# Layer 0 rotary embedding: Q and K projected once, even and odd head dimensions in tiles of their own

## The diff under test

The host orders the columns of Wq and Wk so that the first tile of Q (or K) holds the even dimensions of all heads and the second the odd ones; the swapped copies are gone, from the weights (1280 to 768 columns) and from TensorE's list. The rotation takes its four products per pair of tiles from the two projected banks: even x cos and odd x sin are subtracted, odd x cos and even x sin are added. So a bank is read by two products, and both banks of a pair come free only with the products of the odd tile. The table of cosines and sines is half as large, as both tiles use the same angles. The pair is projected at once, and the times of nearly all items of layer 0 are new, those of batches 0 and 1 too.

```diff
...
@@ -131,36 +131,51 @@
            ([2], [0]), ([2], [3, 1]), ([3], [0]), ([3], [3, 1]), ([2, 3], [2])]
 
 
+AHEAD0 = {
+    ("hi", 0, 0, 0): -0.12, ("hi", 1, 0, 0): -0.317, ("hi", 1, 2, 0): -0.17, ("lo", 0, 2, 0): 0.056, ("park", 1, 0, 0): 0.079,
+    ("park", 1, 3, 0): -0.121, ("qk", 1, 0, 0): 0.031, ("rope", 1, 2, 0): -0.552, ("v", 0, 0, 0): -0.094, ("v", 0, 1, 0): 0.07,
+    ("v_in", 0, 1, 0): 0.058,
+}
+
+
 def front0():
 
 
-    time = {("xt", 1, 0, 0): -8.9, ("stack", 0, 0, 0): -6.52, ("stack", 0, 1, 0): -5.5}
-    for i in range(4):
-        t = -8 + 0.5 * i
-        for j in range(2):
-            time["qk", 0, i, j], time["rope", 0, i, j] = t + 0.2 * j, t + 0.1 + 0.2 * j
-        for kind, late in (("sum", 0.35), ("hi", 0.36), ("rest", 0.85), ("mid", 0.9), ("lo", 0.93), ("park", 0.95)):
-            time[kind, 0, i, 0] = t + late
-        t = (-4.5, -4.0, -3.5, -1.0)[i]
-        for j in range(2):
-            time["qk", 1, i, j], time["rope", 1, i, j] = t + 0.1 + 0.17 * j, t + 0.23 + 0.17 * j
-        for n, kind in enumerate(("sum", "hi", "rest", "mid", "lo", "park")):
-            time[kind, 1, i, 0] = t + 0.46 + 0.09 * n
+    time = {("xt", 1, 0, 0): -8.9, ("stack", 0, 0, 0): -7.25, ("stack", 0, 1, 0): -6.5}
+    for p in range(2):
+        t = -8 + 0.75 * p
+        for n in range(2):
+            time["qk", 0, 2 * p + n, 0] = t + 0.1 * n - 0.15 * p
+            for j in range(2):
+                time["rope", 0, 2 * p + n, j] = t + 0.2 + 0.1 * n + 0.04 * (j if n == 0 else 1 - j)
+            for kind, late in (("sum", 0.36), ("hi", 0.37), ("rest", 0.5), ("mid", 0.52), ("lo", 0.55), ("park", 0.57)):
+                time[kind, 0, 2 * p + n, 0] = t + late + 0.12 * n
+        t = (-4.4, -3.3)[p]
+        for n in range(2):
+            time["qk", 1, 2 * p + n, 0] = t + 0.04 * n
+            for j in range(2):
+                time["rope", 1, 2 * p + n, j] = t + 0.08 + 0.06 * n + 0.03 * (j if n == 0 else 1 - j)
+            for m, kind in enumerate(("sum", "hi", "rest", "mid", "lo", "park")):
+                time[kind, 1, 2 * p + n, 0] = t + 0.21 + 0.3 * n + 0.06 * m
     for i in range(2):
         time["v", 0, i, 0], time["v_in", 0, i, 0] = -4.75 + 0.1 * i, -4.7 + 0.1 * i
+    for item, late in AHEAD0.items():
+        time[item] += late
     return time
 
 
 SHIFTED = {
-    "add": {0: -0.032, 1: -0.093}, "exp": {None: -0.088}, "hi": {0: -0.04, 1: -0.079, 2: 0.027, 3: -0.079},
-    "lo": {0: 0.197, 1: 0.34, 2: 0.033, 3: 0.228}, "logit": {None: 0.02}, "new": {0: -0.174, 1: -0.059},
-    "norm": {0: -0.02, 1: -0.024, 2: 0.006, 3: -0.055}, "o_in": {None: -0.049}, "park": {2: 0.277},
-    "qk": {(0, 0): 0.025, (0, 1): 0.025, (1, 0): 0.025, (1, 1): 0.025, (2, 0): 0.019, (2, 1): 0.08, (3, 0): -0.298, (3, 1): 0.025},
-    "rest": {0: 0.006, 1: 0.109, 2: 0.166, 3: 0.2}, "rope": {(0, 0): -0.084, (0, 1): -0.099, (1, 0): -0.07, (3, 1): -0.103},
-    "split": {None: 0.054}, "stats": {0: -0.063, 1: -0.067}, "sum": {0: -0.183, 1: -0.128, 2: -0.128, 3: -0.128},
-    "turn": {None: 0.078}, "turn_a": {0: 0.097, 1: 0.024}, "turn_o": {0: 0.024, 1: 0.013, 2: 0.014, 3: -0.024},
-    "turn_x": {1: 0.012}, "turned": {None: 0.006}, "v": {0: -0.023, 1: 0.069}, "v_in": {1: 0.029}, "values": {0: 0.037},
-    "x_in": {0: -0.079, 1: -0.063}, "xt": {None: 0.068},
+    "W1": {None: 0.05}, "add": {0: -0.032, 1: -0.093}, "biases": {None: -0.023}, "exp": {None: 0.025}, "fold": {None: -0.129},
+    "fold_in": {None: 0.515}, "g_in": {None: 0.061}, "hi": {0: -0.105, 1: -0.005}, "lo": {0: 0.18, 1: 0.345, 2: 0.141, 3: 0.259},
+    "logit": {None: 0.069}, "mid": {3: -0.026}, "new": {0: -0.174, 1: -0.082}, "norm": {0: -0.047, 1: -0.03, 2: 0.006, 3: -0.055},
+    "norm_g": {None: 0.111}, "o_in": {None: -0.049}, "ones": {None: 0.269}, "out": {0: 0.023},
+    "qk": {(0, 0): 0.034, (1, 0): -0.004, (2, 0): 0.034, (3, 0): 0.004}, "rest": {0: -0.064, 1: 0.283, 2: -0.053, 3: -0.164},
+    "rope": {(0, 0): -0.044, (0, 1): -0.044, (1, 0): 0.034, (1, 1): -0.044, (2, 0): -0.084, (2, 1): -0.044, (3, 0): 0.33, (3, 1): -0.044},
+    "score": {None: 0.021}, "score_in": {None: -0.077}, "send": {None: 0.117}, "split": {None: 0.054}, "squares": {None: -0.116},
+    "stack": {1: 0.034}, "stats": {0: -0.276, 1: -0.203}, "turn": {None: 0.078}, "turn_a": {0: 0.097, 1: 0.024},
+    "turn_g": {None: -0.162}, "turn_o": {0: 0.024, 1: 0.013, 2: 0.014, 3: -0.024}, "turn_x": {1: 0.012}, "turned": {None: 0.006},
+    "v": {0: -0.567, 1: -0.198}, "v_in": {0: -0.46, 1: 0.243}, "values": {0: 0.046, 1: -0.013}, "x": {None: 0.709},
+    "x_in": {0: -0.079, 1: -0.003}, "xt": {None: 0.068},
 }
 
 
@@ -177,14 +192,14 @@
     for b in range(B):
         g0 = NG * b
         at(g0 - 9, "xt", b)
-        for i in range(4):
-            t = g0 - 7 + i
-            for j in range(2):
-                at(t + 0.08 + 0.17 * j, "qk", b, i, j)
-            for j in range(2):
-                at(t + 0.21 + 0.17 * j, "rope", b, i, j)
-            for n, kind in enumerate(("sum", "hi", "rest", "mid", "lo", "park")):
-                at(t + 0.44 + 0.09 * n, kind, b, i)
+        for p in range(2):
+            t = g0 - 6.7 + 2 * p
+            for n in range(2):
+                at(t + 0.04 * n, "qk", b, 2 * p + n)
+                for j in range(2):
+                    at(t + 0.08 + 0.06 * n + 0.03 * (j if n == 0 else 1 - j), "rope", b, 2 * p + n, j)
+                for q, kind in enumerate(("sum", "hi", "rest", "mid", "lo", "park")):
+                    at(t + 0.21 + 0.6 * n + 0.09 * q, kind, b, 2 * p + n)
         for i in range(2):
             at(g0 - 3.62 + 0.67 * i, "stack", b, i)
         at(g0 + 0.01, "x", b)
@@ -258,7 +273,7 @@
 
     def frees(kind, b, i, j):
         if kind == "rope":
-            return [("qk", b, i, j)]
+            return [("qk", b, i - j, 0)] if i % 2 else []
         return [(readers[kind], b, i)] if kind in readers else []
 
     work = Banks(seq, takes, frees, 2)
...
@@ -390,7 +405,7 @@
                                 pe.wait_ge(lp["w_in"], 16)
                             pe.wait_ge(lp[f"xt{b % 2}"], 16 * (b // 2 + 1))
                         bank = claim(("qk", b, i, j))
-                        lo = j * 2 * D + i * P
+                        lo = i * P
                         for c in range(KC):
                             ins = pe.matmul(bank[:, :], w["qkv0"][:, c, lo:lo + P], xT[b % 2][:, c, :],
                                             start=(c == 0), stop=(c == KC - 1))
@@ -400,7 +415,7 @@
                         for t in (2 * i, 2 * i + 1):
                             for c in range(KC):
                                 ins = pe.matmul(bank[:, (t % 2) * D:(t % 2 + 1) * D], xT[b % 2][:, c, t * P:(t + 1) * P],
-                                                w["qkv0"][:, c, 4 * D:5 * D], start=(c == 0), stop=(c == KC - 1))
+                                                w["qkv0"][:, c, 2 * D:3 * D], start=(c == 0), stop=(c == KC - 1))
                         ins.then_inc(lp["v_ps"], 1)
                     elif kind == "max":
                         n = (NG * b + i) * NMAX + j
@@ -631,12 +646,13 @@
                         dve.wait_ge(lp["roots"], 2)
                         dve.tensor_copy(w["route"][:, :, :], wk[bank][:, 0:KC * E].rearrange("p (c e) -> p c e", e=E)).then_inc(read[bank], 1)
                     elif kind == "rope":
-                        dve.wait_ge(lp["qk_ps"], 2 * k + j + 1)
-                        if k >= 2 and j == 0:
+                        of = i ^ j
+                        dve.wait_ge(lp["qk_ps"], 4 * b + of + 1)
+                        if k >= 2:
                             dve.wait_ge(lp["lo"], k - 1)
-                        bank, before = work["qk", b, i, j]
-                        dve.tensor_tensor(halves[:, k % 2, j, :], wk[bank][:, :], w["rope"][:, i % 2, j, :], ALU.mult)\
-                            .then_inc(read[bank], 1)
+                        bank, before = work["qk", b, of, 0]
+                        dve.tensor_tensor(halves[:, k % 2, j, :], wk[bank][:, :], w["rope"][:, j, :], ALU.mult)\
+                            .then_inc(read[bank] if i % 2 else lp["roped"], 1)
                     elif kind == "rest":
                         dve.wait_ge(lp["hi"], k + 1)
                         dve.tensor_tensor(halves[:, k % 2, 1, :], halves[:, k % 2, 0, :], parts[:, k % 2, 0, :], ALU.subtract)\
@@ -790,9 +806,13 @@
                 for kind, b, i, j in seq:
                     k = 4 * b + i
                     if kind == "sum":
-                        is_read(pool, ("qk", b, i, 0))
-                        is_read(pool, ("qk", b, i, 1))
-                        pool.tensor_tensor(halves[:, k % 2, 0, :], halves[:, k % 2, 0, :], halves[:, k % 2, 1, :], ALU.add)\
+                        if i % 2:
+                            is_read(pool, ("qk", b, i - 1, 0))
+                            is_read(pool, ("qk", b, i, 0))
+                        else:
```

(22 more changed lines are left out.)

## What the kernel has to compute

```python
def _rotate_every_two(x):
    x_even = x[..., ::2]
    x_odd = x[..., 1::2]
    return jnp.stack((-x_odd, x_even), axis=-1).reshape(x.shape)
...
q = shape_heads(x @ Wq.T)
k = shape_heads(x @ Wk.T)
v = shape_heads(x @ Wv.T)
cos, sin = _rope_cos_sin(S, hd)
q = q * cos + _rotate_every_two(q) * sin
k = k * cos + _rotate_every_two(k) * sin
scores = jnp.einsum('bhqd,bhkd->bhqk', q, k) * scale
...
attn = jax.nn.softmax(scores.astype(jnp.float32), axis=-1).astype(q.dtype)
out = jnp.einsum('bhqk,bhkd->bhqd', attn, v)
out = out.transpose(0, 2, 1, 3).reshape(B, S, D)
return out @ Wo.T
```

## Where the time went without the edit

| | before |
|---|---|
| time, median of 3 | 1361.81 us |
| profiled execution: its time, its span | 1357.76 us, 1356.0 us |
| TensorE matmul busy | 1208.0 us (89%) |
| VectorE busy | 929.2 us (69%) |
| ScalarE busy | 607.9 us (45%) |
| GpSimd busy | 277.0 us (20%) |
| mean granted TensorE clock | 0.969 |

### Profiler output for the unedited kernel

The page is one execution under the profiler, slowest core; times in us unless marked ns, Lnnn a source line. Parts: engine busy times, 40 slices in busy tenths (PEclk is TensorE's granted clock), DMA queues, the critical chain, the costliest instruction groups (busy, mean ns, idle before and its releaser), DMA issues. The chain is left out here.

```text
span 1356.0 us, 32761 instructions
## 1 busy us (share of the span) xinstructions
PE 1208.0 (89%) x12587; PEld 779.8 (58%) x12641; DVE 929.2 (69%) x2335; ACT 607.9 (45%) x1144; POOL 277.0 (20%) x294
## 2 busy tenths in 40 slices
PE   7589999999999989779999778998989898989865
PEld 3245566655656555449998345555556565655542
DVE  3687767777686766237777668767776768676743
ACT  1044455555454556235554115554545454445441
POOL 3111121212121210111111411222222223212122
PEclk9689999999999999989999888999999999999998
DMA  5443524243342412544221344334251505140000
GB/s 181 129 121 96 148 72 118 80 110 103 87 130 60 130 47 98 186 134 153 71 68 36 95 135 120 98 75 118 57 138 39 148 28 150 38 123 3 19 17 16
DMA packets 68265, 127.88 MB, mean 94 GB/s; under 512 B 8320, under 2 KB 58128, under 8 KB 64656
## 3 DMA queue, kind: packets, MB, share of 16 engines
q1 hardware_dynamic: 65040, 117.38, 31.2%
q0 software_dynamic: 3072, 8.41, 1.9%
HBM read 84.31 MB, written 40.66 MB: 92 GB/s over the span
## 5 line engine op out<-in xcount | busy, mean ns | idle before, releaser
L574 ACT ACTIVATE arena<-pair 128x512 f32<-128x512 f32 x320 | 184.6, 596 | 112.4 <-PE pair L448 107.2
L1511 ACT ACTIVATE second_probs<-pair 128x512 f32<-128x512 f32 (+1 forms) x256 | 135.4, 541 | 195.7 <-PE pair L1373 159.2
L653 DVE TENSOR_REDUCE first_maxima<-bank 128x1 f32<-128x512 f32 (+3 forms) x235 | 146.8, 636 | 55.3 <-PE bank L419 54.5
L1671 DVE TENSOR_REDUCE second_maxima<-bank 128x3 f32<-128x480 f32 (+1 forms) x160 | 105.2, 660 | 58.9 <-PE bank L1340 56.8
L395 PE MATMUL bank<-first_xT,w_qkv 128*128 128x512 f32 x256 | 126.3, 624 | 12.1 <-DMA first_xT<-in_xT 7.9
L441 PE MATMUL pair<-stacks 128*128 128x128 bf16 (+3 forms) x458 | 102.4, 292 | 6.9 <-DMA stacks<-first_m_turned 5.6
L416 PE MATMUL bank<-stacks 96*128 96x512 bf16 (+3 forms) x343 | 87.3, 307 | 14.6 <-DVE first_maxima L653 11.5
L653 DVE TENSOR_REDUCE first_maxima<-pair 128x1 f32<-128x512 f32 (+3 forms) x117 | 74.6, 638 | 25.3 <-PE pair L419 24.8
L1365 PE MATMUL pair<-second_q_stack,second_k_stack 128*32 128x160 bf16 (+4 forms) x2048 | 83.3, 229 | 4.8 <-ACT second_probs L1511 2.8
L448 PE MATMUL pair<-constants_bf 128*128 128x256 bf16 (+1 forms) x320 | 80.7, 252 | 4.3 <-ACT arena L574 1.0
L795 POOL TENSOR_TENSOR first_halves<-first_halves 128x512 f32<-128x512 f32 x32 | 41.5, 1298 | 197.8 <-DVE first_halves L638 197.7
(11 more groups left out here) (344 smaller groups left out, 2583.1 us busy)
## 6 DMA issues: line engine op xcount, KB each, us to landing
stacks<-parked SPq DMA_DIRECT2D x96, 256.0 KB, 5.2
parked<-first_parts SPq DMA_DIRECT2D x32, 384.0 KB, 2.8
second_q_stack<-parked SPq DMA_DIRECT2D x48, 256.0 KB, 5.0
second_k_stack<-parked SPq DMA_DIRECT2D x48, 256.0 KB, 8.2
parked<-second_parts SPq DMA_DIRECT2D x30, 384.0 KB, 2.6
expert_xs<-sorted_x SPq DMA_DIRECT2D x39, 128.5 KB, 2.1
sorted_y<-expert_ys SPq DMA_DIRECT2D x39, 128.0 KB, 1.7
first_xT<-in_xT SPq DMA_DIRECT2D x8, 512.0 KB
```

What stands on the lines that cost most here:

```text
L574: act.activation(PT[:, s:s + len(heads), lo:lo + each], ex[n % 2][:, 0:len(heads) * each].rearrange("p (h q) -> p h q", h=len(heads)), ACT ...
L653: dve.tensor_reduce(nm[:, i, qt, heads[0]:heads[0] + len(heads)], mx[n % 3][:, 0:wide].rearrange("p (h k) -> p h k", h=len(heads)), AX.X, ...
L1511: act.activation(PT[:, s:s + len(heads), lo:lo + each], scores[:, :, 0:each], ACT.Exp, scale=SCALE).then_inc(lp["exps"], 1)
L1671: dve.tensor_reduce(nm[:, i, :, :].rearrange("p t h -> p (t h)")[:, first:end], mx[n % 2][:, 0:(end - first) * wide].rearrange("p (u k) -> ...
```

## Expected

The prediction took TensorE to bound layer 0's body. From 1361.8 us it subtracted 35 us there (85% of 41 us) and about 5 us in the front, giving 1322 us, range 1307 to 1341 us.

## On the chip

Faster: a run takes 2.4% less time than it did.

The kernel after takes 1328.2 us (median of four runs, 1327.53 to 1328.59) against 1361.8 us before (1360.37 to 1361.99): ratio 0.9758, 95% interval 0.9745 to 0.977. That is 33.6 us less; the forecast was 40 us less.

A forecast was written before the change was run, and what follows sets the result against it.

The forecast's parts named there:

- The main cause: Layer 0 body: TensorE is the limit, so halving Q and K projections from 8 banks per batch to 4 shortens it.
- A bank: TensorE's queue in layer 0: four projection records, worth the 1.77 us step to the next matmul, not 2.4 us.
- The discount: Layer 0 body: 85% of the 41 us from 23 banks shows, 35 us, as VectorE's waits come closer.
- The front: Start of layer 0: batch 0 needs only 16 records and two loads shrink; about 5 us gained.
- The feared contention for banks: Layer 0 rotation pairs: both working banks held 2.74 us in 16 pairs, 44 us back, 1365 us; slower given 0.04.
- one gap: Layer 0, while a pair's products hold both working banks: the new order can put score matmuls using other banks there.

## Looking back

### Why the prediction was right, and which of its terms were off

**The main cause holds.** The kernel is faster because TensorE, the limit of layer 0, has half of the f32 projections of Q and K: 32 banks instead of 64, 128 records instead of 256, at 1.77 us a bank in its queue. With each projection computed twice in the changed kernel, TensorE's work as before, it took 1369.8 us, 10.1 us more than the kernel before beside it: all of the 33.6 us gained were gone, and a wait of 9.6 us stands in that run that the kernel before does not have.

**A bank was priced rightly.** The prediction took the step from a bank's first record to the next matmul, 1.77 us, and not four records of 604 ns. In the kernel after, two banks in a row take 3.49 us, 1.75 us each.

**The discount was right in kind and too small.** The prediction counted 23 banks from 100 us on, 41 us, and let 85% of it through, 35 us, as waits would come closer. It was 24 banks, 42.5 us, and from the first exponential at 100 us to the last group of layer 0 the lead over the kernel before grew by 30.1 us, 71%. In batches 2 to 5 it is 77%: 21.7 us for 16 banks, 28.3 us, and TensorE's waits rose there from 2.5 to 7.5 us, for row sends (the copies of 4 KB rows that a group's score matmuls need), for exponentials, and for a bank that the products of a rotation pair still hold. The biggest loss went at one place, which the prediction did not name: TensorE stood still 9.84 us at 132 us for a row send of three times 4 KB that had been issued behind 1.9 MB of expert biases and clearing store and 1.5 MB of stack loads, and ran at a granted clock of 0.65 from 142 to 148 us. With the biases issued one group earlier the longest wait for a row send was 1.0 us, the clock stayed at 1.00, layer 0 ended 10.9 us earlier, and the kernel took 1315.5 us.

**A gain that the prediction did not count hides part of the loss.** Batch 6 took 7.0 us less, and only one bank (1.8 us) is gone there. In the kernel before TensorE waits 4.4 us for row sends in it, after 0.3 us, and with each projection computed twice the batch is as short as in the kernel after, 49.9 us: this gain comes with the new order. It makes the stretch from batch 1 group 2 to batch 7 look like full price, 35.3 us for 20 banks, which at 1.77 us are 35.4; that agreement is luck.

**The front was sized about right.** The prediction counted 5 us there, for the fewer projections of batch 0 and two smaller loads. At the first exponential of batch 0 group 2, at 100 us, where the prediction's count of banks for the body begins, the lead is 4.4 us. So the parts are 4.4 + 30.1 = 34.5 us at the last group of layer 0, where the prediction had 40, and the medians differ by 33.6 us. That it came so close is in part luck, as the new wait and the gain of batch 6 were both missing from the sum. Without the new wait the gain passed the forecast: 44 us against the runs beside it.

**The feared contention for banks is real and small.** The prediction's other side was that both working banks stay taken until the fourth product, at up to 2.74 us for each of two pairs a batch. In the changed kernel the output projection waits 0.4 us a batch for such a bank, with score matmuls standing in the gap; with the old times for the items outside the chain it was 1.0 us.

**What the prediction did not see: in the changed kernel most of the gain needs the new order.** It treated the order as a means to fill one gap. With the times of all items outside the rotation chain put back, the changed kernel took 1352.5 us, 0.52% under the kernel before instead of 2.4%. With all but those of score matmuls, row sends and the matmuls with V put back it took 1368.1 us, slower than before; with only those three put back, 1327.6 us, as fast as the whole change. In the slow one TensorE waited 2.0 to 2.4 us in each of batches 2 to 6 for a row send issued straight behind the load of x and the stack loads, with a clock of 0.84 in the ten microseconds behind it in batch 3, and waited about 1 us each for the transposes of x and for the router. In the old kernel's own order, with its banks held as before and the swapped projections emptied from batch 2 on (37 us of TensorE's time), 22.6 us showed. The reverse is also shown: the new order without the saved work is no faster over the whole kernel, though its batch 6 is. The full gain needs both.

That the single wait falls away with one item moved was measured; which of the items moved by the search carries most of its worth was not isolated, and the traces only point to the load of x and to the V projection.

### What to carry to other kernels

Price work taken from a saturated engine by the step to the next instruction, not by the records' durations; then look for waits in the new order one by one: here 12.4 of the 42.5 us taken from TensorE's list in the body did not show; one wait cost 10.9 us, and batches 2 to 5 lost 6.7 us, most of it in small waits. Compare batch by batch, since over a long stretch a loss and a gain can cancel, as they did here. When the limiting engine's list gets shorter, everything it waits for comes closer: move loads and small transfers along with it. A few KB that the limiting engine waits for must not be issued behind megabytes that nobody needs yet: here one such order cost 10.9 us of layer 0.

### What the runs showed of the hardware

Three rows of 4 KB issued at 129.53 us behind 3.5 MB on the same queue (1.9 MB of biases and clearing store, 1.5 MB of stack loads) let TensorE go on only at 142.10 us, 12.6 us later; with the 1.9 MB issued 13.7 us ahead of the send, TensorE waited 1.0 us at most for a row send. The Trainium skill, "DMA: Bandwidth & Descriptors", section "Queues, rings and completion order", says that descriptors on a DMA engine are consumed in ring order; this case's trace agrees with that. No run separates the order on the queue from the bandwidth that the send shares with the transfers ahead of it.

The granted clock fell at two different waits: in the window behind the idle time of 9.84 us it showed 0.69, and in a kernel with a wait of 2.38 us at the start of batch 3's second group it showed 0.84 behind that. It did not fall at every wait: behind one of 3.53 us in the kernel before (at 481.4 us) the window from 480 to 490 us shows 1.00. In the first case the wait of the engine that sets the pace cost more than its own length: layer 0 ended 10.9 us earlier with the wait cut from 9.84 to 1.0 us.
